# Six Mamba layers in twelve half-stages: C products of some states moved to GpSimd in channel layout, B rows in a ring of five groups, one block for start and loop, and a different route table for each half

**Profiler page.** One profiled execution on the slowest core, in us unless ns is written; L12 is line 12 of the kernel. 1 busy time (PEld: TensorE's weight loads), 2 busy tenths in 40 slices (PEclk: granted clock), 3 DMA queues, 4 the chain that ended last, 5 costly groups with the idle time before them and its releaser, 6 DMA issues. The chain is left out here.

```text
span 841.1 us, 13443 instructions; the slowest of 8 cores (824.3 to 841.1 us)
## 1 busy us (share of the span) xinstructions
PE 729.8 (87%) x4302; PEld 607.1 (72%) x4302; DVE 699.6 (83%) x1067; ACT 638.4 (76%) x1436; POOL 652.3 (78%) x313
## 2 busy tenths in 40 slices
PE   1748999999989889889898898998988988989998
PEld 0636888888878778777787787886877778854555
DVE  3138799899799998999998999989999899755732
ACT  2258889888879989899899898997998988432320
POOL 2049989889799999999999999999999999520000
PEclk9977888888899999999999999999999999995999
DMA  7040030110400300303003012030030200010000
GB/s 178 3 115 0 15 101 1 54 61 1 113 2 2 114 1 17 98 1 114 3 1 115 1 43 72 1 102 1 2 101 1 75 28 1 2 32 0 1 0 26
DMA packets 19865, 33.58 MB, mean 40 GB/s; under 512 B 7890, under 2 KB 13330, under 8 KB 19796
## 3 DMA queue, kind: packets, MB, share of 16 engines
q1 hardware_dynamic: 17922, 32.67, 14.0%
q10 hardware_dynamic: 1874, 0.05, 0.1%
HBM read 31.99 MB, written 0.72 MB: 39 GB/s over the span
## 5 line engine op out<-in xcount | busy, mean ns | idle before, releaser
L733 POOL TENSOR_TENSOR hb<-dx,b_all 128x1024 f32<-128x1024 f32 x192 | 448.3, 2362 | 1.6
L485 ACT ACTIVATE da<-delta,neg_a 128x256 f32<-128x256 f32 (+1 forms) x768 | 333.6, 474 | 34.1 <-DVE hb L794 22.4
L620 PE MATMUL ht<-ident,hb 128*128 128x128 f32 x1536 | 228.5, 286 | 30.0 <-DVE acc L806 16.0
L789 DVE TENSOR_TENSOR_SCAN hb<-da,hb 128x512 f32<-128x512 f32 x192 | 228.3, 1211 | 16.6 <-ACT da L485 9.2
L620 PEld LDWEIGHTS ht<-ident,hb 128*128 128x128 f32 x1536 | 187.3, 147 | 56.7 <-DVE hb L789 20.4
L748 POOL TENSOR_TENSOR acc_p<-acc_p,scaled 128x1024 f32<-128x1024 f32 x72 | 170.3, 2365 | 8.0 <-ACT scaled L515 8.0
L793 DVE TENSOR_TENSOR_SCAN hb<-da,state,hb 128x256 f32<-128x256 f32 x192 | 140.9, 734 | 3.8 <-POOL hb L733 2.0
L794 DVE TENSOR_TENSOR_SCAN hb<-da,state,hb 128x256 f32<-128x256 f32 x192 | 138.8, 723 | 0.0
L571 PE MATMUL fr<-sq,w_in 128*128 128x256 f32 x384 | 100.2, 403 | 3.3 <-DVE xc L772 2.3
L515 ACT ACTIVATE scaled<-ht,c_tok 128x512 f32<-128x512 f32 x144 | 98.3, 683 | 5.4 <-PE ht L620 5.2
L583 PE MATMUL fr<-xs,conv_diag 128*128 128x256 f32 x384 | 95.5, 394 | 0.0
(11 more groups left out here) (169 smaller groups left out, 829.7 us busy)
## 6 DMA issues: line engine op xcount, KB each, us to landing
b_all<-b_dram SPq DMA_DIRECT2D x48, 512.0 KB, 8.0
w_in<-in_L_attn_W_in SPq DMA_DIRECT2D x1, 1024.0 KB
w_int<-in_L_ffn_w_gate SPq DMA_DIRECT2D x3, 256.0 KB, 10.0
w_int<-in_L_ffn_w_up SPq DMA_DIRECT2D x3, 256.0 KB, 10.1
w_int<-in_L_ffn_w_down SPq DMA_DIRECT2D x3, 256.0 KB, 9.1
x_nat<-in_x SPq DMA_DIRECT2D x1, 512.0 KB, 4.5
w_out<-in_L_attn_W_out SPq DMA_DIRECT2D x1, 512.0 KB
v<-in_ctx SPq DMA_DIRECT2D x4, 128.0 KB, 7.3
```

Of the source, the lines that this page charges most:

```text
L485: last = act.activation(da[:, at % DA, t0, t:], delta[:, s % 2, c, t:], ACT.Exp, scale=neg_a[:, c, n:n + 1])
L620: last = pe.transpose(ht[:, (JB * m + j) % HT, c * P:(c + 1) * P], hb[:, m % HB, c, j * P:(j + 1) * P], ident[:])
L733: pool.tensor_tensor(hb[:, m % HB], dx[:], b_all[:, s % 2, m % N, :].unsqueeze(1).broadcast_to([P, EC, T]), ALU.mult).then_inc(dbx_done, 1)
L789: dve.tensor_tensor_scan(flat(h), flat(decays), flat(h), 0.0, ALU.mult, ALU.add).then_inc(scanned, 1)
```

**Starting point.**

| what | us |
|---|---|
| median of three runs (832.67 to 843.03) | 841.78 |
| profiled execution, its own time | 842.87 |
| span of its slowest core (core 3; the cores span 824.3 to 841.1) | 841.1 |
| GpSimd busy | 652.3 (78%) |
| VectorE busy | 699.6 (83%) |
| TensorE busy | 729.8 (87%) |
| ScalarE busy | 638.4 (76%) |
| first `dx` product to the last (24 of them, two per stage) | 53.6 to 673.7 |
| one `hb = dx * B` product on GpSimd, 192 in all | 2.362 |
| one scan of 128x512, first half / second half | 1.211 / 0.734 + 0.723 |
| one save of last columns by ScalarE, 96 in all | 0.20 |
| last product of the loop ends, the tail begins | about 730 |

**Reference program.**

```python
x = x + mamba_stack(layernorm(x))             # this change
x = x + mlstm_attention(layernorm(x), ctx)    # the tail, nearly unchanged
x = x + ffn(layernorm(x))                     # the tail

def mamba_stack(x):
    for _ in range(6):                        # depth
        u = rmsnorm(x); xs, z = split(u @ W_in)              # 512 channels each
        xc = silu(causal_conv4(xs) + conv_b)
        dt, B, C = split(xc @ W_x, [64, 16, 16])
        delta = softplus(dt @ W_dt + b_dt)
        for n in range(16):                   # states
            h[n] = scan(exp(delta * A[n]), delta * B[n] * xc)   # along the tokens
        y = sum_n(h[n] * C[n]) + Dp * xc
        x = (y * silu(z)) @ W_out + 2 * x
    return layernorm_with_affine(x)
```

**Patch.** Routes differ by half. In a first half 2 states go to GpSimd's sum, 5 to `kept`, 2 to a new route and 7 to VectorE; in a second half 6, 5, 1 and 4. On the new route (`ON_C`) the state isn't transposed: GpSimd multiplies h, as it lies, by a row of C that a DMA has spread over the partitions, and TensorE adds the product to the sum in PSUM with one 128x512 matmul per pair of channel blocks. `b_all` shrinks from two stages of B to a ring of five groups of four states. The last columns are copied by DMAs that SyncE issues. The first block is merged into the loop's: each load has its own semaphore, conv and skip diagonals are made on GpSimd, and z of stage 0 comes 13 slots later. The tail has a few more filler matmuls. The tables of slots are shifted.

```diff
-                Y_LAG = 4
+                Y_LAG = 3
-                b_all = sb(s2, "b_all", [P, 2, N, T])
+                RING = 5
+                b_all = sb(s2, "b_all", [P, RING, BN, T])
-                ON_POOL = (1, 2, 4, 5, 7, 9, 10)
-                ON_PE = (8, 13, 14)
+                ON_POOL = ((2, 7), (1, 2, 5, 6, 8, 11))
+                ON_PE = ((1, 9, 12, 14, 15), (7, 9, 13, 14, 15))
+                ON_C = ((6, 8), (3,))
+                C_RING = max(len(on) for on in ON_C) + 1
+                c_all = sb(s2, "c_all", [P, C_RING, T])
+                C_LAG, C_TURN = 3, 1
+                LATE = 13
...
+                        gated = step[0] in ("z", "tz", "g")
+                        for begin in (at, at + LATE) if gated else (at,):
+                            s = w - begin // SLOTS
+                            if begin % SLOTS == q and (not gated or (s == 0) == (begin != at)):
+                                steps.append((step, s))
...  SyncE, loop
+                        def save(m):
+                            n = m % N
+                            sp.wait_ge(scanned, PAIRS * (m + 1))
+                            sp.dma_start(state[:, :, n], hb[:, m % HB, :, T - 1], allow_slow_non_contiguous=True).then_inc(saved[n % SAVES], 16)
+                        EARLY = 11
                         for s in range(STAGES):
+                            if s % HALVES:
+                                for n in range(EARLY):
+                                    save(N * (s - 1) + n)
                             sp.wait_ge(dbc_done, s + 1)
-                            if s >= 2:
-                                sp.wait_ge(dbx_done, N * (s - 1))
...
                             for k in range(B_GROUPS):
+                                at = B_GROUPS * s + k
+                                if at >= RING:
+                                    sp.wait_ge(dbx_done, BN * (at - RING + 1))
+                                sp.dma_start(b_all[:, at % RING], b_dram[states].partition_broadcast(P)).then_inc(b_spread[k], 16)
+                            for k, n in enumerate(ON_C[s % HALVES]):
+                                i = c_steps(N * s) + k
+                                if i >= C_RING:
+                                    sp.wait_ge(weighted, i - C_RING + 1)
+                                sp.dma_start(c_all[:, i % C_RING], b_dram[N + n].partition_broadcast(P)).then_inc(c_loaded(i)[0], 16)
+                            if s % HALVES:
+                                for n in range(EARLY, N):
+                                    save(N * (s - 1) + n)
...  ScalarE
-                                if p == 0 and 0 <= m - 1 < STEPS and (m - 1) // N % HALVES == 0:
-                                    save(m - 1)
...  GpSimd, before hb of state m + AHEAD
-                                pool.wait_ge(h_tr, JB * (m - HB + 1))
-                                pool.wait_ge(saved, saves(m - HB))
+                                if on(ON_C, m - HB):
+                                    pool.wait_ge(weighted, c_steps(m - HB) + 1)
+                                else:
+                                    pool.wait_ge(h_tr, JB * (turned(m - HB) + 1))
+                                pool.wait_ge(*state_kept(m - HB))
...
+                        def weigh(m):
+                            s, i = m // N, c_steps(m)
+                            pool.wait_ge(scanned, PAIRS * (m + 1))
+                            pool.wait_ge(*c_loaded(i))
+                            if s:
+                                pool.wait_ge(y_mm, PAIRS * s)
+                            h = kept[:, len(ON_PE[s % HALVES]) + i - c_steps(N * s)].rearrange("p j (c t) -> p (j c) t", t=T)
+                            pool.tensor_tensor(h, hb[:, m % HB], c_all[:, i % C_RING].unsqueeze(1).broadcast_to([P, EC, T]),
+                                               ALU.mult).then_inc(weighted, 1)
...  TensorE
+                        def join_weighted(s, p, k):
+                            pe.wait_ge(weighted, c_steps(N * s) + k + 1)
+                            h = kept[:, len(ON_PE[s % HALVES]) + k].rearrange("p j e -> p (j e)")
+                            pe.matmul(flat(bank("skip", s, p)), ident[:], h[:, 2 * p * T:(2 * p + 2) * T], start=False, stop=False)
...  start: one wait on all ten loads becomes one per load
-                        dve.wait_ge(w_loaded, 16 * N_LOADS)
+                        dve.wait_ge(rms_in, 16)
+                        dve.wait_ge(xs_w_in, 16)
...  tail
-                    stay_busy(16)
+                    stay_busy(19)
-                    stay_busy(8)
+                    stay_busy(11)
+                    stay_busy(7, OT_BANK)
-                    stay_busy(32)
+                    stay_busy(35)
+                    stay_busy(3)
```

More of the change, by code:

```diff
@@ L254, in build @@
                 hb = sb(s2, "hb", [P, HB, EC, T])
+                x_nat, xn = (hb[:, k].rearrange("p c t -> p (c t)").rearrange("p (j d) -> p j d", j=LC) for k in range(2))
+                bias_rows = hb[0:1, 2, 0:2, :].rearrange("p c t -> p (c t)")
                 NBC = DBC - ONE_ROW
-                b_all = sb(s2, "b_all", [P, 2, N, T])
+                RING = 5
+                b_all = sb(s2, "b_all", [P, RING, BN, T])
                 c_tok = sb(s2, "c_tok", [P, 2, JB, N])
@@ L260, in build @@
                 scaled = sb(s2, "scaled", [P, 2, JB, ED])
-                ON_POOL = (1, 2, 4, 5, 7, 9, 10)
-                ON_PE = (8, 13, 14)
-                kept = sb(s2, "kept", [P, len(ON_PE), JB, ED])
+                ON_POOL = ((2, 7), (1, 2, 5, 6, 8, 11))
+                ON_PE = ((1, 9, 12, 14, 15), (7, 9, 13, 14, 15))
+                ON_C = ((6, 8), (3,))
+                kept = sb(s2, "kept", [P, max(len(ON_PE[k] + ON_C[k]) for k in range(HALVES)), JB, ED])
+                C_RING = max(len(on) for on in ON_C) + 1
+                c_all = sb(s2, "c_all", [P, C_RING, T])
                 state = sb(s2, "state", [P, EC, N])
@@ L273, in build @@
                 fr = pb(s2, "fr", [P, FR, 2, T])
-                FIRST_ON_POOL, K_POOL, K_PE = ON_POOL[0], len(ON_POOL), len(ON_PE)
-                K_DVE = N - K_POOL - K_PE
-                b_dram = nc.dram_tensor("b_dram", [N, T], F32, kind="Internal").ap()
+                ON_DVE = [[n for n in range(N) if n not in ON_POOL[k] + ON_PE[k] + ON_C[k]] for k in range(HALVES)]
+                b_dram = nc.dram_tensor("b_dram", [2 * N, T], F32, kind="Internal").ap()
                 consts = sem("consts")
@@ L289, in build @@
                 b_spread = [sem(f"b_spread_{k}") for k in range(B_GROUPS)]
+                c_spread = [sem(f"c_spread_{k}") for k in range(C_RING - 1)]
                 dl_mm, p_min, p_exp, p_log, delta_done, dx_done = (
@@ L307, in flat, with steps_before, dve_steps, state_kept @@
                     return ap.rearrange("p c t -> p (c t)")
+                def steps_before(m, routes):
+                    s, n = m // N, m % N
+                    return sum(len(routes[k % HALVES]) for k in range(s)) + sum(k < n for k in routes[s % HALVES])
                 def pool_steps(m):
-                    return K_POOL * (m // N) + sum(n < m % N for n in ON_POOL)
+                    return steps_before(m, ON_POOL)
                 def pe_steps(m):
-                    return K_PE * (m // N) + sum(n < m % N for n in ON_PE)
+                    return steps_before(m, ON_PE)
+                def dve_steps(m):
+                    return steps_before(m, ON_DVE)
+                def state_kept(m):
+                    s, n = m // N, m % N
+                    if s % HALVES:
+                        n = N - SAVES + n % SAVES
+                    return saved[n % SAVES], 16 * (N // SAVES * (s // HALVES) + n // SAVES + 1)
+                def c_steps(m):
+                    return steps_before(m, ON_C)
+                def on(routes, m):
+                    return m % N in routes[m // N % HALVES]
+                def c_loaded(i):
+                    return c_spread[i % len(c_spread)], 16 * (i // len(c_spread) + 1)
+                TURNED = [m for m in range(STEPS) if not on(ON_C, m)]
+                def turned(m):
+                    return m - c_steps(m)
                 def h_read(m, j):
-                    if m % N in ON_POOL:
+                    if on(ON_POOL, m):
                         return scaled_done, JB * pool_steps(m) + j + 1
-                    if m % N in ON_PE:
+                    if on(ON_PE, m):
                         return kept_done, JB * pe_steps(m) + j + 1
-                    return y_added, JB * (m - pool_steps(m) - pe_steps(m)) + j + 1
+                    return y_added, JB * dve_steps(m) + j + 1
                 def has_weights(w):
@@ L357, in due @@
                     return [(step, s) for step, s in steps
                             if (has_weights(s) if step[0] in ("weights", "floats") else 0 <= s < STAGES)]
-                JOINS = ("keep", "pool", "y", "rs", "busy")
```

(96 more changed lines are left out.)

294 lines of the change are left out of this document (111 added, 183 removed), and 10 rows, old and new, of the table PE_AT.

**Outcome.** The edit saved 3.4% of the run time.

The kernel after takes 816.08 us (median of six runs, 804.15 to 826.86) against 842.4 us of the kernel before, measured beside it. The ratio is 0.966, with a 95% interval of 0.956 to 0.976, so about 3.4% faster; the prediction was 813 us. The ratio compares fast runs alone, without those in which a die fell well behind at a lowered clock, so it isn't quite the quotient of the two medians.

What follows compares the result with a forecast made beforehand. The prediction took GpSimd to bound the loop, with VectorE the next limit. Its terms for loop, start and tail summed as 841.8 - 15 - 12 - 2 = 813 us, with 796 to 832 as the range.

Steps and rivals of the forecast that it cites:

- In the loop GpSimd sets the pace: Loop: GpSimd, busy 109.0 of 112.5 us for two stages, was taken as the bound, with VectorE close behind at 107.4.
- The next step: Loop: GpSimd falls to 101.9 us busy per two stages, and the gain ends at VectorE, then fullest at 106.0.
- The size of the loop's gain: Loop: two stages take about 110 us, six layers save some 15 us, not the 42 that GpSimd loses.
- The start: Before the first scan: a semaphore per load, diagonals on GpSimd and later z save 12 us of 54.9.
- The tail: Tail: filler matmuls may hold the clock a little better, counted as 2 us.
- The feared way to lose: Loop: late copies and a fuller TensorE at lowered clock leave, with the start's gain, about 835 us; no separate chance given.
- Late copies of single elements: Loop: copies queue behind SyncE's 2 MB of B rows, miss the `hb` ring and stall GpSimd some 5 us per two stages.
- a fuller TensorE suffers more from a lowered clock: Loop: TensorE, at some 104 us per two stages, loses more when the clock is lowered; no separate size given.

**Why the time was right, and where the reason was wrong.**

**The main cause.** Of the 25 us that an undisturbed core (core 5) lost, 824.3 to 799.3, 14.9 are in the eleven stages from the first `dx` product to those of the last stage, and they come with the new routes together with the slots made for them. With both put back and the ring of B rows, the DMA copies, the merged start and the tail left new, the eleven stages took 607.6 us against 607.5 in the kernel before and 592.6 in the kernel after, and the ratio to the kernel before was 0.987 (0.985 to 0.990) instead of 0.966. The start gave 10.0 us, and the last stage and the tail about cancel.

The loop's 14.9 us are a sum of unlike parts. The ten stages behind the first took 553.9 us before, 549.0 with routes and slots put back and 538.6 after; the first stage took 53.6, 58.6 and 54.0. So the rest of the change isn't without effect in the loop: with the old routes and slots it made the ten stages shorter and the first one longer by about the same. Which part of it does either wasn't tried; the copies alone, put back on ScalarE in the new slots, changed a pair of stages by 0.1 us.

**"In the loop GpSimd sets the pace", the prediction's first step, was wrong.** GpSimd was the fullest engine, 107.1 of 110.75 us of two stages, and 3.6 us of idle time looked like the small gaps of a bound engine. But cutting its work in the kernel before by 6.4 us per two stages (its sums on three quarters of the channels), nearly what the change takes off, left the eleven stages at 607.0 us of 607.5; its wait for `delta` at the joint grew instead, from 2.5 to 10.8 us over three joints. Doing VectorE's accumulations on half of the channels, 4.7 us less work, brought them to 597.2. With both cuts they took 594.2 on this core and 595.4 to 596.5 on its undisturbed neighbours, so GpSimd's load was nearly no limit behind VectorE's either. The next step, that the gain ends at VectorE, was half right: in the kernel after, 4.2 us less of VectorE's work made two stages 1.1 us shorter, and 6.4 us less of GpSimd's made them 0.8 us shorter.

**What seems to set the pace.** A stage needs what the stage two before it, the same half of the layer before, hands over: from the last scan of that stage a chain runs through the join, the output projection, norm, convolution and softplus to the `delta` of the next stage but one, over TensorE, ScalarE and VectorE, each piece waiting its turn in an engine that runs in program order. VectorE's timeline of the kernel before on core 5, that chain's pieces only (start, length, what):

```profile
218.63 2.33 DVE L789 TENSOR_TENSOR_SCAN hb<-da,hb 128x512 f32<-128x512 f32 x2
...
231.59 0.68 DVE L817 TENSOR_TENSOR yg<-fr,g 128x512 f32<-128x512 f32 x1
234.77 0.67 DVE L817 TENSOR_TENSOR yg<-fr,g 128x512 f32<-128x512 f32 x1
237.93 0.67 DVE L823 SCALAR_TENSOR_TENSOR xT<-xT,fr 128x512 f32<-128x512 f32 x1
...
272.02 1.28 DVE L780 TENSOR_TENSOR delta<-delta,fr 128x512 f32<-128x512 f32 x2
```

And of the kernel after:

```profile
209.87 1.21 DVE L859 TENSOR_TENSOR_SCAN hb<-da,hb 128x512 f32<-128x512 f32 x1
...
221.30 1.26 DVE L887 TENSOR_TENSOR yg<-fr,g 128x512 f32<-128x512 f32 x2
...
226.34 0.66 DVE L893 SCALAR_TENSOR_TENSOR xT<-xT,fr 128x512 f32<-128x512 f32 x1
...
258.10 1.40 DVE L850 TENSOR_TENSOR delta<-delta,fr 128x512 f32<-128x512 f32 x2
```

From the end of the last scan to `delta` it took 51.1 us (220.96 to 272.02) and takes 47.0 (211.08 to 258.10). VectorE's own waits in two stages tell the same. Before:

```profile
DVE g L776 <- ACT g L440: 2.4, 2, 1.6
DVE hb L789 <- ACT da L485: 1.3, 4, 0.7
```

After:

```profile
DVE xc L842 <- ACT xc L403: 1.2, 1, 1.2
DVE hb L859 <- POOL hb L795: 0.8, 1, 0.8
```

So these two stages lost 3.9 us: 1.8 of VectorE's work and 2.0 of its gaps. The runs show that the new slots don't do it without the new routes: the old routes in the new slots took 642.1 us for the eleven stages, 35 more than in the kernel before (some 6 of them at a lowered clock). The new routes in the old slots weren't run. That it is this chain that binds is read from the traces and not shown by a run, and neither the C route nor any one slot was tried alone. So the mechanism inside the pair of routes and slots stays open. What is plain by arithmetic is that two stages of 106.9 us had no room for GpSimd's old 107.1; its relief was needed for the new time, but alone it gave nothing.

The Trainium skill, Perfetto Trace Analysis, section Identifying the Most-Contended Engine, says that the engine with the highest occupancy is the most contended and is to be optimized first. By that rule it was GpSimd here, at 107.1 of 110.75 us, and the runs disagree: its relief gave 0.5 us of 607.5. The next section of that page, Optimization Strategy, asks which semaphore ends the gaps of the engine, and there the trace agrees: GpSimd's gap at the joint ended with VectorE's `delta`.

**The size of the loop's gain was right in part by luck.** The prediction held the loss of 42 us on GpSimd against the next engine, VectorE, kept 4 us of gaps for it, and came to 2.5 us for two stages and 15 in all; measured were 14.9. It did so from a stretch of 112.5 us that it took for two stages: two whole stages were 110.75, and the "about 110" after were 106.9 to 108.4. VectorE came to 104.1 us busy where 106.0 was forecast and its gaps to 2.8 where 4 were; TensorE rose by 3.4 us at equal clock, where about 4 were forecast. At a granted clock of 1.00 two stages became 3.1 to 3.9 us shorter, more than the 2.5 forecast. Three stages of core 5 that stood at 0.97 then took 4.3 us of it back (55.6 to 55.8 us instead of 54.3), against 1.4 us in the kernel before. The first stage gained nothing (54.0 us after, 53.6 before). With no stage at 0.97 in either kernel the loop would have gained an estimated 17 to 18 us.

**The start: right, a little short.** Forecast were 12 us from a semaphore per load, diagonals on GpSimd and a later z, measured 10.0 (52.23 to 42.20). With routes and slots back it was still 42.5 us, and the whole kernel kept 1.3%. The projection began at 20.65 us where "near 19" was forecast, 7.1 earlier than before on that core. The way from there to `dx` became 2.9 us shorter, which the trace gives to z out of the way; no run moved z alone.

**The tail: nothing shown.** Forecast were 2 us, from fillers that may hold the clock. The tail took 98.06 us at a mean granted clock of 0.91 before and 96.57 at 0.93 after on core 5 (medians of the eight cores 99.6 and 96.8), but with the same new tail it took 102.8 us at 0.87 in the run with routes and slots back. So its spread from run to run is larger than the term, and no run had the fillers alone. The last stage cost 1.4 us more, which was not foreseen.

**The feared way to lose had two parts.** Late copies of single elements didn't happen: they landed in 2.0 us (median; 10.8 at most), GpSimd waited 1.7 us for them in the whole span, and with the copies back on ScalarE the eleven stages took 592.6 us, as with the DMAs. The other part, that a fuller TensorE suffers more from a lowered clock, is borne out on a small scale by the 4.3 us against 1.4 above. The 835 us given for this way aren't the sum of its terms: a stall of 5 us per two stages is 30 us in all, and added to the forecast of 813 it gives 843.

**What to carry to other kernels.**

When four engines are 90% to 97% busy in a loop, the fullest isn't thereby the bound: look at what its remaining gap waits for, and cut its work to part of the width in one run before moving work off it. Route tables and the slots of an in-order schedule are one thing; judge or undo them together. Cut the trace at the same marks on an undisturbed core, and compare stage by stage with the granted clock beside it: start, loop and tail then add up to the measured difference, two parts that cancel in a sum come to light, and a term such as the tail's can be told from noise.

**What was not expected of the hardware.**

A cut of GpSimd's sums from 1024 to 768 elements took 2.37 us to 1.83 us, 77% of the time for 75% of the elements, and left VectorE's operations as long as they were (scans 1.212 us, accumulations 0.726). Ninety-six DMAs of 512 single elements each raised core 5's packets from 22,923 (the kernel after with ScalarE's saves) to 73,610 and the share of the loop's queue from 16.8% to 19.9%, and moved no stage by more than 0.1 us. Stages at a granted clock of 1.00 repeat to a few hundredths of a microsecond over cores and runs of the kernel after (52.5 and 54.35 us), and a second-to-first stage at 0.97 takes 1.4 to 1.5 us more. For part of the loop some cores, of either die, run at a lowered clock: in one run of the kernel after with ScalarE's saves such a core stood at about 0.8 for two stages (64.5 and 58.3 us) and took 612.2 us for the eleven stages, and core 2 of the same die took 592.5, a difference of more than the whole of the change's gain in the loop.
